# Both loops of a four-block transformer kernel written out, and the row maxima of a self attention turned by one transpose per group

## The chip, the cores and the metric

The kernel runs on one core of a Trainium2 chip. Its time is device microseconds of one execution; the kernel before took 3842.86 us, the median of three runs (3840.98 to 3849.9). The core has five engines that run their own instruction lists and meet only through semaphores: TensorE (PE; the loading of its stationary operand is shown apart as PEld), VectorE (DVE), ScalarE (ACT), GpSimd (POOL) and SyncE (SP), which here only issues DMAs.

## The reference

Four blocks follow each other on an input `x` of 4 batches x 1024 tokens x 256 features. The first is a mixture of experts; the other three are a transformer block, a block with modulated layer norms, and a cross attention alone. Attentions have 16 heads of 16 features; the context of a cross attention is 77 tokens. Cut to what matters (each self attention and each cross attention has this form):

```
def _L0(x, ...):                      # experts
    nx = _layer_norm(x, g, b)
    weights = softmax(nx @ Wq @ (bank @ Wk).T * H ** -0.5)
    combined = concat([nx, weights @ (bank @ Wv), anchor])
    h = silu(einsum('btc,ecr->bter', combined, e_w1) + e_b1)
    routed = sum((einsum('bter,erh->bteh', h, e_w2) + e_b2) * softmax(combined @ router_W + router_b))
    return x + sigmoid(...) * (routed @ out_w + out_b)
def mha(x, ctx, ...):
    scores = einsum('bqhd,bkhd->bhqk', q, k) / sqrt(HD)     # masked in one cross attention
    attn = softmax(scores, axis=-1)
    return einsum('bhqk,bkhd->bqhd', attn, v) @ wo + bo
def _L1(x): x += mha(ln(x), ln(x)) + t_sa; x += mha(ln(x), context, mask) + t_ca; x += gelu mlp(ln(x)) + t_mlp
def _L2(x): the same with modulated norms and gates, without a mask
def _L3(x): x + cross attention of modulated norms
```

Two self attentions (1024 queries on 1024 keys) per batch are thus in it, eight in all.

## The kernel before

**Loops.** After a prologue the program has two loops of four passes, one pass per batch: "experts" (L0, some 143 us a pass) and "blocks" (L1 to L3, some 800 us a pass). Each engine has its own loop instruction and body (`Fori`; experts: PE line 782, ACT 1240, DVE 1510, POOL 1774; blocks: SP 603, PE 911, ACT 1309, DVE 1631, POOL 1791). In "blocks" all engines walk one list of steps, `PASS`, which `pass_schedule()` writes out by hand for the modules L1sa, L1ca, L1mlp, L2sa, L2ca, L2mlp, L3ca; an engine issues its part of each step in the list's order. A wait names the steps that it needs; class `Marks` counts the semaphores' increments and `upto` turns the steps into a threshold. In a loop the threshold is `it * total + n`, with `it` a register, so a register addition stands ahead of most waits.

**A self attention** works on eight groups (g, n): four heads by 512 queries each. Exp needs each row's maximum first, so scores are computed twice:

- A(g, n, t, j), 16 per group: PE multiplies 128 queries with 1024 keys into two PSUM banks (two matmuls, `ps<-ks,qs` in the profile), and DVE reduces them to two half maxima, negated (line 1716, tile `mxh`).
- both(g, n): DVE takes the smaller of the two halves into `mx` (line 1725): for each of the four 128-query blocks t, four columns, one for each head.
- M(g, n): PE transposes `mx`, block by block (line 1061), into four PSUM rows of 512; ACT copies them to `mrow` (line 1381); SP moves them by two DMAs (line 628, in `stack_maxima`) into the spare rows of the stacked queries `qs`.
- S(g, n, kt, j): PE computes the scores the other way round, 128 keys x 512 queries for a head, the maximum being subtracted by that spare row (`ps<-qs,ks` in the profile). The first S of a group waits for the DMAs' semaphore `maxima_stacked`. ACT takes exp (line 1397) into `probs`.
- PV, or its two halves PVh and PV: the value products of a unit (g, n, kt), four heads in column tiles, two units behind the scores.

The list puts 20 A ahead of the first S; then each of the 64 units takes about two A along, as long as there are some. M(0, 0) comes one A into the next group, the other M four A into it, and the scores of that group start about two units behind M. A cross attention has M as well (twice, with transposes of 16 columns, copies of 16 x 512 and two DMAs each), and is not touched. The matmuls share line 671, a helper.

Of the kernel before, what the change touches and what calls it, by code (L numbers as in the profile page):

```python
# [37 lines left out]
NH = N // HALF  # L38
TPH = HALF // P
HEADS, HD = 16, 16  # L40
GH = 4
# [9 lines left out]
MAXROW = 32  # L51
# [22 lines left out]
class Marks:  # L74
# [3 lines left out]
    def __init__(self, known=None):  # L78
        self.known, self.count, self.at, self.bank = known, {}, {}, {}
        self.start, self.total = {}, {}  # L80

    def add(self, sem, step=None, by=1):

        self.count[sem.name] = self.count.get(sem.name, 0) + by
        if step is not None:
            assert (sem.name, step) not in self.at, step
            self.at[sem.name, step] = self.count[sem.name]
        return by

    def open(self, loop):  # L90

        self.before = dict(self.count)
        for name, n in self.count.items():
            self.start.setdefault((loop, name), n)

    def close(self, loop):
        for name, n in self.count.items():
            body = n - self.before.get(name, 0)
            if body:
                self.total[loop, name] = body  # L100
                self.count[name] += (B - 1) * body

    def upto(self, loop, it, sem, steps):

        if self.known is None:
            return it + 1
        k = self.known
        n = max([k.at[sem.name, step] for step in steps] or [k.start[loop, sem.name]])
        total = k.total.get((loop, sem.name), 0)
        return it * total + n if total else n  # L110

    def put(self, step, bank):
        self.bank[step] = bank

    def where(self, step):
        return 0 if self.known is None else self.known.bank[step]

# [3 lines left out]
KIND = dict(MODULES)  # L121
# [180 lines left out]
def stacked(e, lo, hi):  # L302

    return slice(STACK * e + lo, STACK * e + hi)
# [40 lines left out]
def build(nc, T, M):  # L345
    ctx = ExitStack()
    with ctx:
# [17 lines left out]
        qs = place("qs", [P, PAIRS, N], F32R)  # L365
# [67 lines left out]
        mrow = place("mrow", [P, N], offset=at[0] - 4 * N)  # L433
# [17 lines left out]
        ident = place("ident", [P, P])  # L451
# [11 lines left out]
        small = place("small", [P, 128])  # L463
# [6 lines left out]
        mx = place("mx", [P, 2, TPH, HEADS])  # L470
        mxh = place("mxh", [P, 2, TPH, 2, 2, 2])
# [22 lines left out]
        ps = ctx.enter_context(nc.psum_tensor("ps", [P, 8, HALF], F32))  # L494
# [16 lines left out]
        maxima_stacked = [[sem(f"maxima_{g}_{n}_stacked") for n in range(NH)] for g in range(GROUPS)]  # L511
# [32 lines left out]
        LOADED = 16  # L544
# [23 lines left out]
        def _(sp):  # L568
# [31 lines left out]
            for k, n in enumerate(("wq", "wk", "wv", "wo")):  # L600
                sp.dma_start(w256(0, k), wide(T[f"L1_sa_{n}"])).then_inc(slot_loaded[0], M.add(slot_loaded[0], ("L1sa", k), LOADED))
            M.open("blocks")
            with sp.Fori(0, B) as it:
                def upto(sem, *steps):
# [17 lines left out]
                def stack_maxima(tag):  # L622

                    for g, n in [(g, n) for g in range(GROUPS) for n in range(NH)] if KIND[tag] == "self" else [(0, 0), (0, 1)]:
                        z, w, _, step = maxima_of(tag, g, n)
                        sp.wait_ge(act_done, upto(act_done, (tag,) + step))
                        for e in range(2):
                            sp.dma_start(qs[stacked(e, MAXROW, MAXROW + 1), 2 * g:2 * g + w // 2, n * HALF:(n + 1) * HALF].bitcast(F32),
                                         mrow[e:w:2, z * HALF:(z + 1) * HALF]
                                         ).then_inc(maxima_stacked[g][n], M.add(maxima_stacked[g][n], (tag, e), LOADED))  # L630

# [29 lines left out]
                stack_maxima("L3ca")  # L661
            M.close("blocks")


        @block.tensor
        def _(pe):
            owner = {}
# [112 lines left out]
            ins.then_inc(mm_done, M.add(mm_done, "mods"))  # L780
            M.open("experts")
            with pe.Fori(0, B) as it:
                def upto(sem, *steps):
# [117 lines left out]
                turn(upto, "ln0")  # L901
            M.close("experts")


            owner.clear()
            TAIL = {("OT", (GROUPS - 1, NH - 1)): 0, ("aT", (NH - 1, 0)): 1, ("aT", (NH - 1, 1)): 0, ("o", (2,)): 1, ("o", (3,)): 0}
            rings = {"small": 0, "single": 0, "wide": 0}
            used, USED = [0] * 7, [0] * 7
            asked = {t: 0 for t in KIND}
            M.open("blocks")  # L910
            with pe.Fori(0, B) as it:
                def upto(sem, *steps):
# [3 lines left out]
                for name in PASS:  # L916
# [135 lines left out]
                    elif kind == "M":  # L1052
# [6 lines left out]
                        pe.wait_ge(dve_done, upto(dve_done, last, *dve_was))  # L1059
                        for t in range(TPH):  # L1060
                            ins = pe.transpose(ps[0:w, a, t * P:(t + 1) * P], mx[:, z, t, 0:w], ident[:])
                    elif kind == "S":
# [94 lines left out]
                    ins.then_inc(mm_done, M.add(mm_done, name))  # L1157
            M.close("blocks")


        @block.scalar
        def _(act):
# [74 lines left out]
            for n in range(NH):  # L1237
                affine_split(before, "pre", lambda c: col("L0_ln_gamma", c), lambda c: col("L0_ln_beta", c), n)
            M.open("experts")
            with act.Fori(0, B) as it:  # L1240
                def upto(sem, *steps):
# [47 lines left out]
                store(upto, it, 1)  # L1289
            M.close("experts")  # L1290

# [15 lines left out]
            GELU = {"L1mlp": (ACT.Gelu, "L1_b1"), "L2mlp": (ACT.Gelu_apprx_tanh, "L2_fc1_b")}  # L1307
            M.open("blocks")
            with act.Fori(0, B) as it:
                def upto(sem, *steps):  # L1310
                    return M.upto("blocks", it, sem, steps)

                for name in PASS:
# [61 lines left out]
                    elif kind == "M":  # L1375
# [41 lines left out]
                    elif kind == "out":  # L1417
# [3 lines left out]
                                      x[:, 2 * t2:2 * t2 + 2, :]).then_inc(out_stored[t2], M.add(out_stored[t2], "out", LOADED))  # L1421
            M.close("blocks")
            for t2 in range(4):
# [5 lines left out]
        def _(dve):  # L1429
# [78 lines left out]

            M.open("experts")
            with dve.Fori(0, B) as it:  # L1510
                def upto(sem, *steps):
# [87 lines left out]
                for kind, n, e in EXPERT_ORDER:  # L1599
# [23 lines left out]
            M.close("experts")  # L1623

# [4 lines left out]
            dve.memset(v[:], 1.0)  # L1629
            M.open("blocks")  # L1630
            with dve.Fori(0, B) as it:
                def upto(sem, *steps):
# [3 lines left out]
                for name in PASS:  # L1636
# [81 lines left out]
                    elif kind == "both":  # L1718
# [14 lines left out]
                    elif kind == "OT":  # L1733
# [11 lines left out]
                        turned.append((tag, "tok", g, n))  # L1745
            M.close("blocks")


        @block.gpsimd
        def _(pool):  # L1750
# [20 lines left out]
            for n in range(NH):  # L1771
                split_tokens(before, "pre", hTl0, n)
            M.open("experts")
            with pool.Fori(0, B) as it:
# [12 lines left out]
                for n in range(NH):  # L1787
                    split_tokens(upto, "ln0", hTl0, n)
            M.close("experts")
            M.open("blocks")  # L1790
            with pool.Fori(0, B) as it:
                def upto(sem, *steps):
                    return M.upto("blocks", it, sem, steps)

                for name in PASS:
# [37 lines left out]
                    elif kind == "P":  # L1833
# [6 lines left out]
                                           ).then_inc(pool_done, M.add(pool_done, name))  # L1840
            M.close("blocks")

# [58 lines left out]
```

## Time and profile before

| | |
|---|---|
| median of three runs | 3842.86 us |
| profiled execution, its own time | 3843.73 us |
| its span | 3841.8 us |
| mean granted clock of TensorE | 0.961 |
| instructions | 70740 |

The profile is of one execution of the program. Busy times are sums over an engine's instructions; register, branch, semaphore and DMA-issuing instructions do not count as busy. A name such as `qs<-mrow` is the tile written and the tile read. A row's `[0.41 <-DVE mx L1725]` is the idle time of that engine ahead of it and the instruction that ended it; "issue" there means that the engine waited for nothing that the profile shows. PEclk 1.00 is TensorE's full clock of 2.4 GHz.

### The profile page before, as it was taken

How to read it: one execution, taken by the hardware profiler on the slowest of the kernel's cores; microseconds unless marked ns; L12 is line 12 of the kernel's file. 1: busy time of each engine (PE TensorE's matmuls, PEld its weight loads, DVE VectorE, ACT ScalarE, POOL GpSimd, SP SyncE). 2: the span in 40 equal slices, each digit the busy share in tenths (PEclk: the TensorE clock that was granted, in tenths of full speed). 3: DMA queues.
4: the chain of work that ended last, by engine and by line, in shares of the span. 5: the costliest groups of instructions: out<-in, count | busy, mean ns of one | idle time of the engine just before them, and what ended most of it. 6: DMA issues, size and time to landing. Idle time of an engine off the chain costs nothing.

```text
span 3841.8 us, 70740 instructions
## 1 busy us (share of the span) xinstructions
PE 3485.2 (91%) x22481; PEld 2047.1 (53%) x22481; DVE 2221.3 (58%) x3509; ACT 2354.1 (61%) x4074; POOL 832.7 (22%) x546
## 2 busy tenths in 40 slices
PE   8999998998999888988998889989988899899988
PEld 6777765435644654446435644465446443564455
DVE  3324324875486547943875559536945487538654
ACT  2333334786577646874785558765875578657764
POOL 0322323003400511024003410051024100340051
PEclk8989989999999999999999999999999899999999
DMA  4001002000000001001000010000000100000000
GB/s 172 7 28 33 6 28 87 2 13 24 27 2 2 24 21 37 2 24 38 2 2 13 13 56 2 24 23 16 2 13 12 56 2 13 24 27 2 2 19 17
DMA packets 71606, 87.65 MB, mean 23 GB/s; under 512 B 11055, under 2 KB 60786, under 8 KB 71158
## 3 DMA queue, kind: packets, MB, share of 16 engines
q1 hardware_dynamic: 46310, 63.23, 5.0%
q10 hardware_dynamic: 24976, 20.15, 1.7%
q8 instruction: 201, 3.29, 0.4%
q14 instruction: 119, 0.97, 0.1%
HBM read 72.49 MB, written 9.56 MB: 21 GB/s over the span
## 4 chain that ended last, share of the span: by engine, by line
issue 70%; POOL 15%; PE 11%; DVE 3%; ACT 1%; POOLq 0%; DMA 0%; SPq 0%; DVEq 0%; ACTq 0%
PE ps L671 10%; POOL hidl L1785 3%; POOL hidl L1821 3%; POOL x L1812 2%; DVE ctxk L1665 2%; POOL ql L1839 1%; POOL hTl L1761 1%; POOL small L1754 1%; POOL W2l L1832 1%; POOL W2h L1830 1%; POOL W1h L1830 1%; POOL kl L1839 1%; PE ps L1112 1%; DVE ow L1731 0%; PE ps L978 0%
## 5 line engine op out<-in xcount | busy, mean ns | idle before, releaser
L1397 ACT ACTIVATE probs<-ps 128x512 f32<-128x512 f32 (+1 forms) x2176 | 1220.8, 636 | 281.4 <-PE ps L671 229.1
L1716 DVE TENSOR_REDUCE mxh<-ps 128x2 f32<-128x1024 f32 x1024 | 1213.5, 1221 | 173.9 <-PE ps L671 168.0
L671 PE MATMUL ps<-probs,v 128*32 128x256 f32 (+2 forms) x7616 | 727.5, 454 | 6.3 <-ACT probs L1397 6.3
L671 PE MATMUL ps<-ks,qs 64*128 64x512 f32 x2048 | 482.7, 481 | 56.6 <-DVE mxh L1716 46.2
L1754 POOL TENSOR_TENSOR small<-small 128x4 f32<-128x4 f32 x66 | 67.9, 1029 | 2059.2 <-DVE small L1442 2059.2
L671 PE MATMUL ps<-qs,ks 64*128 64x512 f32 x2048 | 463.1, 428 | 0.3
L671 PEld LDWEIGHTS ps<-ks,qs 64*128 64x128 f32 x2048 | 190.9, 184 | 422.0 <-DVE mxh L1716 196.8
L671 PEld LDWEIGHTS ps<-qs,ks 64*128 64x128 f32 x2048 | 256.5, 186 | 187.6 <-ACT probs L1397 135.1
L671 PEld LDWEIGHTS ps<-probs,v 128*32 128x32 f32 (+1 forms) x7616 | 150.2, 108 | 271.3 <-ACT probs L1397 205.0
L671 PE MATMUL ps<-hT,slot 128*128 128x512 f32 x448 | 237.6, 664 | 20.9 <-ACT hT L1179 8.2
L1713 DVE TENSOR_REDUCE mx<-ps 128x4 f32<-128x312 f32 x384 | 166.0, 478 | 137.8 <-PE ps L671 135.3
L1365 ACT ACTIVATE qs<-ps,cols 128x512 fp32r<-128x512 f32 x288 | 180.6, 690 | 94.2 <-PE ps L671 93.8
L671 PE MATMUL ps<-slot,hT 128*128 128x256 f32 x896 | 218.6, 389 | 9.4 <-ACT hT L1408 9.4
L1785 POOL TENSOR_TENSOR hidl<-hid,hidh 128x512 fp32r<-128x512 f32 x96 | 127.3, 1328 | 355.4 <-ACT hid L1272 355.2
L1682 DVE TENSOR_TENSOR x<-x,ps 128x512 f32<-128x512 f32 x80 | 55.0, 688 | 253.5 <-PE ps L671 253.5
L671 PEld LDWEIGHTS ps<-slot,hT 128*128 128x128 f32 x896 | 164.5, 191 | 58.9 <-issue 24.0
L1741 DVE RECIPROCAL rc<-ps 128x16 f32<-128x16 f32 x160 | 41.1, 257 | 263.3 <-PE ps L1112 263.3
L1112 PE MATMUL ps<-ident,ow 128*128 128x128 f32 x640 | 104.0, 285 | 77.5 <-ACT ow L1403 43.8
L1269 ACT ACTIVATE hidh<-ps,cols 128x512 fp32r<-128x512 f32 x96 | 66.3, 691 | 162.1 <-PE ps L671 162.1
L1821 POOL TENSOR_TENSOR hidl<-hid,hidh 128x512 fp32r<-128x512 f32 x128 | 162.0, 1292 | 8.3 <-ACT hid L1415 5.9
L1839 POOL TENSOR_TENSOR ql<-whole,qh 128x512 fp32r<-128x512 f32 x80 | 101.8, 1272 | 272.9 <-ACT whole L1350 272.9
L978 PE MATMUL ps<-ident,tok 128*128 128x128 f32 x448 | 78.4, 313 | 85.1 <-DVE tok L1448 69.8
(218 smaller groups left out, 6033.2 us busy)
## 6 DMA issues: line engine op xcount, KB each, us to landing
slot<-in_L_w SPq DMA_DIRECT2D x8, 1024.0 KB, 9.8
slot<-in_L_fc_w SPq DMA_DIRECT2D x8, 1024.0 KB, 5.2
xin<-in_x ACTq DMA_DIRECT2D x5, 1024.0 KB, 5.9
x_after_block<-x ACTq DMA_DIRECT2D x20, 256.0 KB, 2.3
xin<-x_after_block SPq DMA_DIRECT2D x5, 1024.0 KB, 5.5
ew<-in_L_e_w SPq DMA_DIRECT2D x6, 768.0 KB, 14.3
x<-in_x ACTq DMA_DIRECT2D x4, 1024.0 KB, 7.2
out<-x ACTq DMA_DIRECT2D x16, 256.0 KB, 2.3
```

The source lines that it names most:

```text
L671: return pe.matmul(out, lhsT, rhs, start=start, stop=stop)
L978: ins = pe.transpose(ps[:, b, i * P:(i + 1) * P], tok[:, t, c * P:(c + 1) * P], ident[:])
L1112: ins = pe.transpose(ps[:, a, i * P:(i + 1) * P], ow[:, o:o + P], ident[:])
L1365: ins = act.activation(qs[:, pair, n * HALF:(n + 1) * HALF], ps[:, b, :], ACT.Identity, bias=qs_rows)
L1397: ins = act.activation(dst, src, ACT.Exp, scale=SCALE)
L1665: dve.tensor_scalar(ctxk[:], ctxk[:], mvc[:, 0:1], rstdc[:], ALU.subtract, ALU.mult).then_inc(dve_done, M.add(dve_done, "ctxn"))
L1713: dve.tensor_reduce(mx[:, z, t, j0:j0 + GH], ps[:, a, 0:GH * SP_].rearrange("p (j s) -> p j s", s=SP_), AX.X, ALU.max, negate=True).then_i ...
L1716: dve.tensor_reduce(mxh[:, z, t, j // 2, j % 2, :], ps[:, a:a + 2, :], AX.X, ALU.max, negate=True).then_inc(dve_done, M.add(dve_done, name))
L1754: pool.tensor_tensor(rstd[:, tt], ve[:, tt], nhalf[:, tt], ALU.pow).then_inc(pool_done, M.add(pool_done, (tag, "rstd", h)))
L1785: pool.tensor_tensor(hidl0[:, (E * n + e) % 2, m % 4, :], hid0[:, m % 4, :], hidh0[:, (E * n + e) % 2, m % 4, :].bitcast(F32), ALU.subtrac ...
L1821: pool.tensor_tensor(hidl[:, n, m, :], hid[:, n, m, :], hidh[:, n, m, :].bitcast(F32), ALU.subtract).then_inc(pool_done, M.add(pool_done, ...
L1839: pool.tensor_tensor(lo[:, c, part], whole[:, whole_of(name)[0], 0:kn], hi[:, c, part].bitcast(F32), ALU.subtract).then_inc(pool_done, M.a ...
```

## The change

Both loops are written out: each engine's list holds the four passes one after another, `Marks.passes` yields `it` as a number, and every threshold is a constant. TensorE's bookkeeping of PSUM banks starts afresh at each pass, as it did in the loop's body. In the self attentions the minimum is written in the order (head, query block) into 16 columns side by side, one transpose turns them into 16 rows of 128, ACT copies 16 x 128, and SP issues four DMAs, one for each head (four rows of 128 each into 512 of the spare row), in place of two. The value products in two halves stay as they are. The core of the diff, in this order: `Marks`; a loop's head (SP's here; the others alike, and the closing `M.close` goes); SP's `stack_maxima`, whose old form stays for a cross attention; TensorE's M, likewise; ScalarE's M; VectorE's both.

```
+    def passes(self, loop):
+        for it in range(B):
+            self.now = (loop, it)
+            for name, n in self.count.items():
+                self.start.setdefault((loop, it, name), n)
+            yield it
+        self.now = None
     def upto(self, loop, it, sem, steps):
...
-        n = max([k.at[sem.name, step] for step in steps] or [k.start[loop, sem.name]])
-        total = k.total.get((loop, sem.name), 0)
-        return it * total + n if total else n
+        if not steps:
+            return k.start[loop, it, sem.name]
+        return max(k.at[sem.name, (loop, it) if (sem.name, (loop, it), step) in k.at else None, step] for step in steps)
...
-            M.open("blocks")
-            with sp.Fori(0, B) as it:
+            for it in M.passes("blocks"):
...
-                        for e in range(2):
-                            sp.dma_start(qs[stacked(e, MAXROW, MAXROW + 1), 2 * g:2 * g + w // 2, n * HALF:(n + 1) * HALF].bitcast(F32),
-                                         mrow[e:w:2, z * HALF:(z + 1) * HALF]
+                            for j in range(GH):
+                                sp.dma_start(qs[stacked(j % 2, MAXROW, MAXROW + 1), 2 * g + j // 2, n * HALF:(n + 1) * HALF].bitcast(F32),
+                                             mrow[TPH * j:TPH * (j + 1), z * HALF:z * HALF + P]
...
-                        for t in range(TPH):
-                            ins = pe.transpose(ps[0:w, a, t * P:(t + 1) * P], mx[:, z, t, 0:w], ident[:])
+                            ins = pe.transpose(ps[0:TPH * GH, a, 0:P], mx[:, z, 0, :], ident[:])
...
-                        act.activation(mrow[0:w, z * HALF:(z + 1) * HALF], ps[0:w, M.where(name), :], ACT.Copy
+                        k, m = (w, HALF) if cross else (TPH * GH, P)
+                        act.activation(mrow[0:k, z * HALF:z * HALF + m], ps[0:k, M.where(name), 0:m], ACT.Copy
...
-                        dve.tensor_tensor(mx[:, z, :, 0:GH].rearrange("p t (c e) -> p t c e", e=2), mxh[:, z, :, :, 0, :], mxh[:, z, :, :, 1, :], ALU.min
+                        dve.tensor_tensor(mx[:, z, 0, :].rearrange("p (c e t) -> p t c e", t=TPH, e=2), mxh[:, z, :, :, 0, :], mxh[:, z, :, :, 1, :], ALU.min
```

## Rows read from the trace of the kernel before

**Rows 1.** The page, busy time of each engine over the span.
```profile
PE 3485.2 (91%) x22481; PEld 2047.1 (53%) x22481; DVE 2221.3 (58%) x3509; ACT 2354.1 (61%) x4074; POOL 832.7 (22%) x546
```
**Rows 2.** Windows of the first attention: us; PE, PEld, DVE, ACT, POOL busy; PEclk, DMA, GB/s.
```profile
766.53:788.40 21.87, 21.36 (x196) 9.13 (x200) 19.83 (x20) 18.14 (x34) 0.00 (x0) 1.00 0.01 1
...
832.00:855.34 23.34, 21.21 (x156) 7.65 (x154) 11.37 (x12) 17.36 (x34) 0.00 (x0) 0.93 0.15 46
```
**Rows 3.** Timeline at an M among scores: start, us, engine, line, operation, tiles, form.
```profile
760.10 0.50 PE L671 MATMUL ps<-ks,qs 64*128 64x512 f32 x2
...
760.53 0.60 PE L1061 MATMUL ps<-ident,mx 128*4 128x128 f32 x4
...
761.49 0.64 PE L671 MATMUL ps<-probs,v 128*32 128x256 f32 x8
...
761.78 1.18 SPq L628 DMA_DIRECT2D qs<-mrow  x2
...
762.06 0.18 PEld L671 LDWEIGHTS ps<-ks,qs 64*128 64x128 f32 x2 [0.41 <-DVE mxh L1716]
```
**Rows 4.** Timeline behind it: a score pair without M, and that group's first scores.
```profile
764.53 0.50 PE L671 MATMUL ps<-ks,qs 64*128 64x512 f32 x2
...
765.20 0.64 PE L671 MATMUL ps<-probs,v 128*32 128x256 f32 x8
...
765.87 0.25 PEld L671 LDWEIGHTS ps<-qs,ks 64*128 64x128 f32 x2
```
**Rows 5.** Groups by line and form: count | busy us, mean ns | idle before, releaser.
```profile
L1061 PE MATMUL ps<-ident,mx 128*4 128x128 f32 x256 | 39.1, 276 | 16.8 <-DVE mx L1725 16.8
L1381 ACT ACTIVATE mrow<-ps 4x512 f32<-4x512 f32 x64 | 37.6, 588 | 44.7 <-PE ps L1061 44.7
L1371 ACT ACTIVATE kz<-ps,cols 64x78 fp32r<-64x78 f32 x80 | 25.8, 323 | 10.3 <-PE ps L671 9.1
L1061 PE MATMUL ps<-ident,mx 128*16 128x128 f32 x96 | 14.5, 274 | 13.2 <-DVE mx L1713 13.2
```
**Rows 6.** Timeline of the lead of the first attention, from M(0, 0) on.
```profile
688.74 0.60 PE L1061 MATMUL ps<-ident,mx 128*4 128x128 f32 x4 [0.41 <-DVE mx L1725]
689.38 0.59 ACT L1381 ACTIVATE mrow<-ps 4x512 f32<-4x512 f32 x1 [0.40 <-PE ps L1061]
689.99 1.33 SPq L628 DMA_DIRECT2D qs<-mrow  x2
...
692.60 0.41 PEld L671 LDWEIGHTS ps<-qs,ks 64*128 64x128 f32 x2 [0.39 <-issue]
```
**Rows 7.** One line's instructions, SP's issues: ns least/median/most, first to last; waits.
```profile
L628 SPq DMA_DIRECT2D qs<-mrow x176: 558/575/712, 690.0 to 3810.0; - x176
```
**Rows 8.** Timeline at the first and third turn of the blocks' loop.
```profile
1438.37 0.43 DVE L1432 BATCH_NORM_STATS2 small<-xin 128x6 f32<-128x256 f32 x1 [2.47 <-issue]
...
3040.59 0.75 DVE L1432 BATCH_NORM_STATS2 small<-xin 128x6 f32<-128x256 f32 x2 [2.32 <-issue]
...
1442.74 2.30 PE L978 MATMUL ps<-ident,tok 128*128 128x128 f32 x8 [7.56 <-DVE tok L1448]
```
**Rows 9.** TensorE's branches (blocks, experts), a line of additions, and the experts' turn.
```profile
L911 PEldq COMPARE_BRANCH  x4: 82/4157/4370, 1431.7 to 3834.7; - x4
...
L782 PEldq COMPARE_BRANCH  x4: 83/218/248, 197.4 to 627.5; - x4
...
L1073 PEldq ALU_OP  x2132: 32/32/32, 692.4 to 3820.4; - x194
...
347.13 0.71 PE L671 MATMUL ps<-a,whole 128*128 128x81 f32 x2 [4.34 <-ACT whole L1189]
```
**Rows 10.** Windows of the first and the seventh attention, and one tail; columns as above.
```profile
693.13:722.84 29.71, 26.05 (x193) 13.52 (x196) 23.57 (x22) 19.45 (x37) 0.00 (x0) 1.00 0.01 1
3094.78:3127.16 32.38, 28.73 (x193) 14.10 (x196) 24.08 (x23) 19.44 (x37) 0.00 (x0) 0.89 0.01 1
...
3236.26:3258.11 21.85, 19.63 (x156) 7.27 (x156) 11.38 (x12) 17.24 (x35) 0.00 (x0) 1.00 0.17 50
```

More of the change, by code:

```diff
@@ L79, in __init__ @@
         self.known, self.count, self.at, self.bank = known, {}, {}, {}
-        self.start, self.total = {}, {}
+        self.start, self.now = {}, None
     def add(self, sem, step=None, by=1):
@@ L85, in add @@
         if step is not None:
-            assert (sem.name, step) not in self.at, step
-            self.at[sem.name, step] = self.count[sem.name]
-        return by
[L90 to L101, printed above, removed]
+            assert (sem.name, self.now, step) not in self.at, step
+            self.at[sem.name, self.now, step] = self.count[sem.name]
+        return by
+    def passes(self, loop):
[5 more added lines that the diff above has]
+        self.now = None
     def upto(self, loop, it, sem, steps):
@@ L107, in upto @@
         k = self.known
-        n = max([k.at[sem.name, step] for step in steps] or [k.start[loop, sem.name]])
-        total = k.total.get((loop, sem.name), 0)
-        return it * total + n if total else n
+        if not steps:
+            return k.start[loop, it, sem.name]
+        return max(k.at[sem.name, (loop, it) if (sem.name, (loop, it), step) in k.at else None, step] for step in steps)
     def put(self, step, bank):
-        self.bank[step] = bank
+        self.bank[self.now, step] = bank
     def where(self, step):
-        return 0 if self.known is None else self.known.bank[step]
+        return 0 if self.known is None else self.known.bank[self.now, step]
 MODULES = [("L1sa", "self"), ("L1ca", "cross"), ("L1mlp", "mlp"), ("L2sa", "self"), ("L2ca", "cross"), ("L2mlp", "mlp"),
@@ L626, in stack_maxima @@
                         sp.wait_ge(act_done, upto(act_done, (tag,) + step))
-                        for e in range(2):
-                            sp.dma_start(qs[stacked(e, MAXROW, MAXROW + 1), 2 * g:2 * g + w // 2, n * HALF:(n + 1) * HALF].bitcast(F32),
-                                         mrow[e:w:2, z * HALF:(z + 1) * HALF]
-                                         ).then_inc(maxima_stacked[g][n], M.add(maxima_stacked[g][n], (tag, e), LOADED))
+                        if KIND[tag] == "cross":
+                            for e in range(2):
+                                sp.dma_start(qs[stacked(e, MAXROW, MAXROW + 1), 2 * g:2 * g + w // 2, n * HALF:(n + 1) * HALF].bitcast(F32),
+                                             mrow[e:w:2, z * HALF:(z + 1) * HALF]
+                                             ).then_inc(maxima_stacked[g][n], M.add(maxima_stacked[g][n], (tag, e), LOADED))
+                        else:
+                            for j in range(GH):
+                                sp.dma_start(qs[stacked(j % 2, MAXROW, MAXROW + 1), 2 * g + j // 2, n * HALF:(n + 1) * HALF].bitcast(F32),
+                                             mrow[TPH * j:TPH * (j + 1), z * HALF:z * HALF + P]
+                                             ).then_inc(maxima_stacked[g][n], M.add(maxima_stacked[g][n], (tag, j - GH + 2), LOADED))
                 stack_maxima("L1sa")
@@ L661, in _ @@
                 stack_maxima("L3ca")
-            M.close("blocks")
         @block.tensor
@@ L780, in _ @@
             ins.then_inc(mm_done, M.add(mm_done, "mods"))
-            M.open("experts")
-            with pe.Fori(0, B) as it:
+            for it in M.passes("experts"):
                 def upto(sem, *steps):
@@ L901, in _ @@
                 turn(upto, "ln0")
-            M.close("experts")
-            owner.clear()
             TAIL = {("OT", (GROUPS - 1, NH - 1)): 0, ("aT", (NH - 1, 0)): 1, ("aT", (NH - 1, 1)): 0, ("o", (2,)): 1, ("o", (3,)): 0}
[L907 to L911, printed above, removed]
+            USED = [0] * 7
+            for it in M.passes("blocks"):
+                owner.clear()
+                rings = {"small": 0, "single": 0, "wide": 0}
+                used = [0] * 7
+                asked = {t: 0 for t in KIND}
                 def upto(sem, *steps):
@@ L1059, in _ @@
                         pe.wait_ge(dve_done, upto(dve_done, last, *dve_was))
-                        for t in range(TPH):
-                            ins = pe.transpose(ps[0:w, a, t * P:(t + 1) * P], mx[:, z, t, 0:w], ident[:])
+                        if cross:
+                            for t in range(TPH):
+                                ins = pe.transpose(ps[0:w, a, t * P:(t + 1) * P], mx[:, z, t, 0:w], ident[:])
+                        else:
+                            ins = pe.transpose(ps[0:TPH * GH, a, 0:P], mx[:, z, 0, :], ident[:])
                     elif kind == "S":
@@ L1157, in _ @@
                     ins.then_inc(mm_done, M.add(mm_done, name))
-            M.close("blocks")
         @block.scalar
@@ L1238, in _ @@
                 affine_split(before, "pre", lambda c: col("L0_ln_gamma", c), lambda c: col("L0_ln_beta", c), n)
-            M.open("experts")
-            with act.Fori(0, B) as it:
+            for it in M.passes("experts"):
                 def upto(sem, *steps):
@@ L1289, in _ @@
                 store(upto, it, 1)
-            M.close("experts")
             act.wait_ge(xin_loaded, (B + 1) * LOADED)
@@ L1307, in _ @@
             GELU = {"L1mlp": (ACT.Gelu, "L1_b1"), "L2mlp": (ACT.Gelu_apprx_tanh, "L2_fc1_b")}
-            M.open("blocks")
-            with act.Fori(0, B) as it:
+            for it in M.passes("blocks"):
                 def upto(sem, *steps):
@@ L1421, in _ @@
                                       x[:, 2 * t2:2 * t2 + 2, :]).then_inc(out_stored[t2], M.add(out_stored[t2], "out", LOADED))
-            M.close("blocks")
             for t2 in range(4):
@@ L1507, in _ @@
             ins.then_inc(dve_done, M.add(dve_done, "mods"))
-            M.open("experts")
-            with dve.Fori(0, B) as it:
+            for it in M.passes("experts"):
                 def upto(sem, *steps):
@@ L1622, in _ @@
                         start(1)
-            M.close("experts")
             dve.wait_ge(mm_done, M.upto("blocks", 0, mm_done, ()))
@@ L1629, in _ @@
             dve.memset(v[:], 1.0)
-            M.open("blocks")
-            with dve.Fori(0, B) as it:
+            for it in M.passes("blocks"):
                 def upto(sem, *steps):
@@ L1745, in _ @@
                         turned.append((tag, "tok", g, n))
-            M.close("blocks")
         @block.gpsimd
@@ L1772, in _ @@
                 split_tokens(before, "pre", hTl0, n)
-            M.open("experts")
-            with pool.Fori(0, B) as it:
+            for it in M.passes("experts"):
                 def upto(sem, *steps):
@@ L1788, in _ @@
                     split_tokens(upto, "ln0", hTl0, n)
-            M.close("experts")
-            M.open("blocks")
-            with pool.Fori(0, B) as it:
+            for it in M.passes("blocks"):
                 def upto(sem, *steps):
@@ L1840, in _ @@
                                            ).then_inc(pool_done, M.add(pool_done, name))
-            M.close("blocks")
 _OUT = (B, N, D)
```

## The prediction

> **What bounds the kernel now.** I read the busy shares first. TensorE is busy 3485 of the 3841.8 us of the span, VectorE and ScalarE hardly two thirds of that [rows 1]. A share over the whole span hides stages, so next come windows of the self attentions, of which there are eight (two per pass, four passes) and which make up most of the run. Look at the stretch of eight units in their middle [rows 2]: of 21.87 us TensorE works 21.36, VectorE 19.83, ScalarE 18.14, at the full clock of 2.4 GHz (granted clock 1.00). An instruction fewer on TensorE is time saved there; one fewer on the others is not, as long as they keep their 2.0 and 3.7 us of room. In the tail of an attention (832.00 to 855.34 us [rows 2]) no row maxima are left to take and VectorE is idle half of the time; the change has little there. The timeline then tells what one M (the transposes of a group's maxima) costs in the bound stretch, and where its result is waited for; the rows of the DMA issue, of the loops' ends and of the register instructions give the rest.
>
> The profiled execution took 3843.73 us (span 3841.8), 0.87 above the median of the runs, 3842.86. I sum against the 3843.73 and take 0.87 off at the end.
>
> **a) Three transposes fewer per M.** From the first matmul of a score pair to the value products behind it are 761.49 − 760.10 = 1.39 us where an M lies between [rows 3], and 765.20 − 764.53 = 0.67 where none does [rows 4]. An M with four transposes thus costs 0.72. The four take 0.60 from the first start to the last end and 0.276 each [rows 3, 5], so their starts are (0.60 − 0.276)/3 = 0.108 apart, and with one transpose 3 × 0.108 = 0.325 goes. There are 64 M (256 transposes of 4 columns [rows 5], four each). In each attention the first lies ahead of the first scores, where TensorE waits; the other seven stand among scores and value products. 56 × 0.325 = −18.2 us. Bounds: nothing, if something else sets the pace there (a rival below), and 0.72 − 0.276 = 0.44 each, −24.9, if the transpose's own start-up were all that stayed. A transpose of 16 columns in place of 4 costs the same: 274 against 276 ns [rows 5]. I take −18.2, the spacing that the row itself shows.
>
> The copy on ScalarE falls from 4 x 512 (588 ns) to 16 x 128. The nearest row is a copy of 64 x 78 at 323 ns [rows 5]; I take 0.32, so 0.27 less. ScalarE isn't the bound in the bound stretch, so there it only makes the bank free earlier. VectorE's minimum writes the same 16 numbers in another order: I take nothing, since VectorE has 2.0 us of room in eight units [rows 2], and even 0.1 us on it would hide there.
>
> **b) Four DMAs instead of two.** SP issues one in 0.575 us (the median [rows 7]); two take 1.18 us with the gap in a later group [rows 3] and 1.33 in the first lead [rows 6], so a further one starts 0.61 to 0.76 behind the one before it. I take 0.62, near the row that repeats in the later groups, so two put the last landing back by 1.24 (with 0.76 it would be 0.28 more, 2 us over the eight leads). Bounds: 0.575 each (issue alone) and 1.31 each (the whole 2.61 us from the first issue, 689.99, to the first scores' weight load, 692.60 [rows 6], halved, as if each landed after the other).
>
> Ahead of an attention this is on the path: M(0,0) at 688.74, copy, two issues, then the scores' weights at 692.60 with nothing but the issue itself named as what held them [rows 6]; the landing is the last thing to come. There −0.325 (transposes) − 0.27 (copy) + 1.24 = +0.64, eight times: **+5.2 us** (bounds, −0.6 + 2 × 0.575 = +0.55, or 4.4; and −0.6 + 2.62 = +2.0, or 16).
>
> In the other 56 groups the first issue is at 761.78 [rows 3] and the scores that need it load at 765.87 [rows 4], 4.09 later, where 2.61 does: 1.48 of room. Afterwards the copy is 0.27 shorter, and the issue and the scores both come 0.325 earlier; 1.48 + 0.27 − 1.24 = 0.51 is left. So no wait: 0. What covers the DMAs is the two units of TensorE work between M and the scores; without it each group would lose what the lead loses.
>
> The bytes per DMA halve (4 KB to 2 KB). I give nothing for it. The Trainium skill (DMA: Bandwidth & Descriptors, "Anatomy of one DMA — SWDGE (gpsimd) path") says that about 2.0 us of a transfer are fixed, whatever its size; with it the smaller transfers land no sooner and term b stays +5.2. No row of before shows this queue with another small size, so it isn't shown here.
>
> SP has no other work between these issues, and what stands behind them in its queue are weight loads for later modules, each of which waits for a far later step; four issues of 0.6 in an interval of some 22 us don't delay them.
>
> **c) Loops written out.** At the end of a pass of the loop over blocks VectorE stands 2.47, 2.41 (the second, not shown) and 2.32 us with no releaser named but "issue", and then starts the statistics of the next pass [rows 8]; TensorE has finished its own branch (4.16 to 4.37 us, the last pass, which falls through, 0.08 [rows 9]) and waits 7.56 us for VectorE's normalised tokens [rows 8]. So VectorE's branch is on the path and TensorE's isn't. Three turns: 2.47 + 2.41 + 2.32 = 7.20; of an ordinary start I leave 0.05 each: **−7.0 us**. Late next is the chain itself: statistics, tokens, TensorE's transposes. ScalarE's and TensorE's branches both end within it. Bounds: 0, and 3 × 4.37 = −13 if TensorE's were what counted.
>
> In the loop over experts the branch takes 0.22 us [rows 9], and TensorE waits 4.34 us for ScalarE's `whole` after it [rows 9]: 0.
>
> With constants as thresholds the register additions ahead of waits go. They run ahead of the engine's work and only count where an addition comes between a release and the weights it lets go. The likeliest lines have 2132 of them at 32 ns [rows 9]: 68 us if every one counted. But in the bound stretch TensorE's idle time in all is 0.51 of 21.87 us [rows 2], which over the eight attentions (8 × 8 such stretches) is 33 us for every cause, and most of these gaps name a ScalarE or VectorE release. I take 0.032 at one wait per unit, 64 units: **−2 us**, bounds 0 and −15 (about half of the 33).
>
> **Sum:** −18.2 + 5.2 − 7.0 − 2 = −22.0. 3843.73 − 22.0 = 3821.7; less 0.87: 3821 us.
>
> **The rivals.** *1. M's saving isn't cashed.* If the next scores wait for exp or for a bank anyway, TensorE is only idle sooner. For it: VectorE lies 2.0 and ScalarE 3.7 us under the stretch [rows 2], little room. Against it: the matmuls of A, M and the value products follow each other with no named wait [rows 3], and the one weight load that waits for VectorE there, 0.41 us, does so beside matmuls: TensorE's idle time is 0.51 us in eight units [rows 2]. Then +5.2 − 7.0 − 2 = −4: 3839.
>
> *2. The four DMAs land one after another (slower).* Place: SP's queue between M and S. Price: 1.31 us for each further one, the upper bound above. The lead gives +2.0 × 8 = +16; in the 56 others the room of 1.48 + 0.27 = 1.75 is passed by 2.62 − 1.75 = 0.87, +49; with −18.2 − 7.0 − 2 that makes +38: 3881. With d per DMA, −27.2 + 8 (2d − 0.6) + 56 (2d − 1.75) is above +7.7 from d = 1.08 us on. Against it: the two of before start 0.61 to 0.76 apart, which the issue by itself accounts for [rows 7]. A rule of the skill speaks for it: the Trainium skill (DMA: Bandwidth & Descriptors, "Rules for kernel authors") says of two transfers to disjoint partition halves "Don't bother — they serialize". Whether that holds for 2 KB pieces no row of before shows.
>
> *3. The clock.* In the seventh attention the stretch behind the lead ran at a granted 0.89 and took 32.38 us, in the first at 1.00 and 29.71 [rows 10]; TensorE had been waiting before it. A longer wait in the lead could put all others there: +2.7 × 7 = +19, 3840. The other way, tails ran at 0.93 in 23.34 us [rows 2] and once at 1.00 in 21.85 [rows 10]; if seven went to 1.00, −1.5 × 7 = −10: 3811.
>
> *4. Registers count for more.* The −15 in place of −2: 3808.
>
> *5. Written-out code stalls as a branch does.* Code four times as long has to come from somewhere: if the start of each pass still stood as VectorE's turn does, the 7.0 would stay, and each of three turns of the experts' loop would cost TensorE's 4.2 us [rows 9] that it hasn't now: −15.0 + 12.6 = −2.4, 3840. Against it: a pass over the blocks is some 800 us of straight code already, and in the stretch of [rows 2] TensorE's idle time leaves no place for such a stall.
>
> **How the numbers follow.** Forecast 0.61 (its own range 3813 to 3830: a at −24.9 with b at +4.4, and half of a's gain); rival 1 0.09, rival 2 0.06, rival 3 0.04 for the dearer and 0.07 for the cheaper clock, rival 4 0.09, rival 5 0.04. The range 3804 to 3840 takes in rivals 1, 3, 4 and 5 and leaves out rival 2 and what the sizes of the others may be off by, some 0.15. A measurement of this kernel can tell 0.2%, 7.7 us, from no change. Faster by more: 0.61 + 0.07 + 0.09 = 0.77; within: 0.09 + 0.04 + 0.04 = 0.17; slower: 0.06.
>
> **What would show it.** One transpose of 16 columns per M, and about 1.07 us from the score pair to the value products around it: a. The eight units of [rows 2] in about 21.5 us: a is cashed. The first scores' weights some 3.2 us after the first of four issues, and no wait on `qs<-mrow` later in the attention: b; a named wait of the scores for that DMA in every group is rival 2. VectorE's idle time ahead of the statistics under 0.2 us at the turns of a pass: c; over 2 us, rival 5. Granted clocks in the stretches of [rows 10] tell rival 3. The prediction is wrong if M became cheaper by 0.3 us and the stretch no shorter, or if the path at a turn of a pass was TensorE's and not VectorE's.

## The result and the profile after

The changed kernel took 3801.09 us, the median of four executions (3793.29 to 3812.11); before took 3841.92 in the runs beside them. The ratio is 0.9902, 95% interval 0.9877 to 0.9928. The forecast was 3821, range 3804 to 3840: the sign was right, the gain about 38 us where 22 were forecast. The median lies 3 us below the range, which the interval (3794.7 to 3814.3) reaches into. The profiled execution took 3808.84 us.

The page of the changed kernel, busy time of each engine over the span of 3807.1 us, against [rows 1]:

```profile
PE 3435.5 (90%) x22289; PEld 2018.6 (53%) x22289; DVE 2225.9 (58%) x3509; ACT 2328.3 (61%) x4071; POOL 830.8 (22%) x546
```

TensorE lost 192 instructions, three for each of 64 M, and 50 us of busy time. Three transposes of 0.11 us each, 64 times, are 21 of it; the other 29 have to be looked for.

The same stretch of eight units as in [rows 2], then the tail of the first attention, then two passes over the experts (columns as there):

```profile
752.77:774.15 21.38, 20.95 (x193) 8.92 (x197) 19.80 (x20) 17.93 (x35) 0.00 (x0) 1.00 0.01 2
816.94:841.13 24.19, 21.85 (x153) 7.47 (x152) 11.38 (x12) 17.16 (x35) 0.00 (x0) 0.86 0.14 45
303.82:445.66 141.84, 136.83 (x684) 103.77 (x683) 49.08 (x111) 48.16 (x87) 38.32 (x30) 0.94 0.08 24
445.66:583.66 138.00, 132.99 (x684) 102.33 (x683) 52.23 (x111) 47.94 (x87) 38.84 (x30) 0.96 0.08 24
```

Eight units went from 21.87 to 21.38 at the full clock, with three instructions fewer on TensorE. The tail, whose work differs by the three transposes of its one M alone, got dearer: 24.19 at a granted clock of 0.86, against 23.34 at 0.93 in [rows 2]. The experts' passes, whose instructions are unchanged, took 141.84 and 138.00 us. The same pass before (the next took 143.37 as well):

```profile
310.21:453.58 143.37, 138.19 (x684) 104.75 (x683) 49.18 (x110) 48.45 (x87) 38.58 (x30) 0.93 0.07 23
```

The number of TensorE's instructions is the same (684), its busy time is 1.4 and 5.2 us less, and the granted clock is higher: that is the clock, not the code; the two passes of the changed kernel, with equal code, differ by 3.84 us as well. From the first to the last of TensorE's instructions the four passes took 568.98 us before and 555.23 after: 13.8 us in this execution, where the prediction had 0. TensorE's busy time in them is 13 us less, nearly half of the 29.

The timeline at an M of the changed kernel, without the weight loads, against [rows 3]:

```profile
746.64 0.50 PE L671 MATMUL ps<-ks,qs 64*128 64x512 f32 x2
747.07 0.28 PE L1063 MATMUL ps<-ident,mx 128*16 128x128 f32 x1
747.28 0.53 PE L671 MATMUL ps<-qs,ks 64*128 64x512 f32 x2
747.39 0.27 ACT L1380 ACTIVATE mrow<-ps 16x128 f32<-16x128 f32 x1
747.68 2.42 SPq L629 DMA_DIRECT2D qs<-mrow  x4
747.74 0.64 PE L671 MATMUL ps<-probs,v 128*32 128x256 f32 x8
```

From the score pair to the value products are 1.10 us, where 1.39 were. The copy takes 0.27 in place of 0.59. The four issues take 2.42, 0.62 for each further one.

The lead of the first attention, against [rows 6], and the turn of the first pass over the blocks, against [rows 8]:

```profile
676.14 0.27 PE L1063 MATMUL ps<-ident,mx 128*16 128x128 f32 x1 [0.42 <-DVE mx L1720]
...
676.74 2.53 SPq L629 DMA_DIRECT2D qs<-mrow  x4
...
680.38 0.26 PEld L671 LDWEIGHTS ps<-qs,ks 64*128 64x128 f32 x2 [0.91 <-DMA qs<-mrow]
...
1421.62 0.69 DVE L1677 TENSOR_TENSOR x<-x,ps 128x512 f32<-128x512 f32 x1 [1.04 <-PE ps L671]
1422.23 1.40 DVE L1430 BATCH_NORM_STATS2 small<-xin 128x6 f32<-128x256 f32 x4
...
1426.63 0.71 PE L977 MATMUL ps<-ident,tok 128*128 128x128 f32 x2 [5.05 <-DVE tok L1446]
```

From M(0, 0) to the first scores' weights are 4.24 us where 3.86 were (over the eight attentions 4.15 in the mean, where 3.79 were). At the turn, VectorE's statistics follow its last addition with no idle time named; TensorE waits 5.05 us there, not 7.56.

### The profile page after: what moved, and what is told of

Same layout as the page of the kernel before. It is cut to its first block, busy times and chain, and to the rows that moved or that the text cites. A ratio compares the mean times of both kernels' runs of the same rounds, so it can differ in the third digit from the quotient of the medians.

```text
span 3807.1 us, 59346 instructions
## 1 busy us (share of the span) xinstructions
PE 3435.5 (90%) x22289; PEld 2018.6 (53%) x22289; DVE 2225.9 (58%) x3509; ACT 2328.3 (61%) x4071; POOL 830.8 (22%) x546
## 4 chain that ended last, share of the span: by engine, by line
PE 74%; DVE 13%; ACT 9%; issue 2%; POOL 2%; DMA 0%; SPq 0%; ACTq 0%; DVEq 0%; POOLq 0%
PE ps L671 69%; ACT probs L1396 5%; DVE mxh L1711 5%; PE ps L1114 3%; DVE ctxk L1660 2%; DVE ow L1726 1%; PE ps L977 1%; DVE tok L1446 1%; DVE small L1430 1%; DVE x L1677 1%; DVE mx L1708 1%; POOL hidl L1812 1%; ACT ow L1402 1%; POOL small L1748 1%; ACT qs L1363 1%
## 5 line engine op out<-in xcount | busy, mean ns | idle before, releaser
L671 PE MATMUL ps<-hT,slot 128*128 128x512 f32 x448 | 232.5, 652 | 21.7 <-issue 8.5
```

The costliest lines, as they stand in the source:

```text
L671: return pe.matmul(out, lhsT, rhs, start=start, stop=stop)
```

## The experiments

Executions of one kernel lie 14 to 39 us apart, so a single difference of medians says little. What orders them is the clock. Call half-clock time 2 x (1 - mean granted clock) x span: the time at 1.2 in place of 2.4 GHz. Over all 146 executions of these ten kernels and of before, one line fits with a remainder of 2.0 us (standard deviation): time = a kernel's own part + 0.465 us (+-0.01) for each us of half-clock time. So each kernel has two numbers, its own part (below, against before, +-1) and its half-clock time.

| kernel | executions | mean us | half-clock us | own part |
|---|---|---|---|---|
| before | 58 | 3839.7 | 297 | 0 |
| changed, first time | 4 | 3801.9 | 262 | -21.9 |
| changed, once more | 6 | 3802.3 | 262 | -21.5 |
| M alone | 12 | 3830.4 | 305 | -13.2 |
| both loops written out alone | 11 | 3842.2 | 329 | -12.5 |
| experts' loop written out alone | 12 | 3842.2 | 305 | -1.6 |
| changed, experts as a loop | 6 | 3803.7 | 265 | -21.3 |
| changed, two DMAs | 6 | 3814.9 | 304 | -28.2 |
| changed, eight DMAs | 6 | 3910.7 | 321 | +59.9 |
| two DMAs, TensorE kept at work | 6 | 3792.9 | 243 | -21.7 |
| changed, pass later (4) | 8 | 3823.7 | 298 | -16.7 |
| changed, pass later (8) | 11 | 3822.7 | 290 | -13.9 |

Both sets of executions of the changed kernel together have an own part of -21.6. (The expectations were written with the fit of the runs then there: 0.455 and 298 or 299.)

**M alone.** The kernel before, with the maxima's part of the diff only and the loops as they were.

```
-            for it in M.passes("blocks"):
+            with pe.Fori(0, B) as it:
```

> The kernel before with its loops, and only the maxima changed: one transpose of 16 columns, a copy of 16 x 128, four DMAs. Theory 1 (M alone makes the stretch shorter, all of the 0.45 us that eight units lost with the whole change): eight units in 21.42 us, and 56 x -0.45 + 8 x 0.6 = -20 us against before, ratio 0.9947. Theory 2 (M saves the 0.325 that the spacing of the transposes says, the rest is the register additions): eight units in 21.54, -18.2 + 5.2 = -13 us, ratio 0.9966. Theory 3 (the clock is what moved): the stretch as in one of these, but the time off by more than 5 us from -13 to -20, with the total of the stretches at half clock changed by twice that.

Ratio 0.9976 (0.9959 to 0.9993). Own part -13.2: theory 2, the spacing of the transposes, at -13. The stretch of eight units is this:

```profile
762.19:783.66 21.47, 20.97 (x193) 8.93 (x196) 19.82 (x20) 17.92 (x34) 0.00 (x0) 1.00 0.01 3
```

The window is 0.40 shorter than in [rows 2], but single windows differ by some 0.1. Taken from one M to the next, over the five middle groups of each of the eight attentions (all at the full clock), a group took 21.82 us before and 21.52 here: the gain is 0.30. 305 us at half clock in place of 297 gave 4 back.

**Both loops written out, M as before.**

```
-                            ins = pe.transpose(ps[0:TPH * GH, a, 0:P], mx[:, z, 0, :], ident[:])
+                            ins = pe.transpose(ps[0:w, a, t * P:(t + 1) * P], mx[:, z, t, 0:w], ident[:])
```

> Both loops written out with constant thresholds, the maxima as before (four transposes, two DMAs). Forecast's terms: -7.0 at the three turns of the blocks, -2 for registers, 0 in the experts: -9 us, ratio 0.9977, eight units in 21.87 - 0.03. Theory 2 (registers hold the rest of the stretch's gain): eight units in 21.75 and -7 - 7 = -14 us. Theory 3 (writing out shifts the stretches at half clock, above all in the experts' passes, which took 13 us less in the profile of the changed kernel): -20 us or more, with fewer 10 us stretches at half clock in the experts' passes.

Ratio 1.0011 (0.9994 to 1.0028): no gain in the time. Yet the own part is -12.5, more than the forecast's -9, and the half-clock time 329, the most of all these kernels: 32 x 0.465 = 15 us ate it. Its eight units:

```profile
752.68:774.37 21.69, 21.27 (x196) 9.09 (x200) 19.81 (x20) 18.10 (x35) 0.00 (x0) 1.00 0.01 2
```

With all 196 instructions still there a group is 0.12 shorter than before's, 21.70 from one M to the next: what went from between them is the register additions (12996 in the trace of before over all engines, none here). With both changes a group takes 21.40, so in the groups the two parts add up: -0.30, -0.12 and -0.42. The -20 of theory 3 did not come, although this profile too has the shorter experts' passes (142.1, 137.8 and 141.8 us from the start of one to the next).

**The experts' loop alone written out.**

```
-            M.open("experts")
-            with pe.Fori(0, B) as it:
+            for it in M.passes("experts"):
```

> Only the loop over the experts written out; the loop over the blocks and the maxima as before. Forecast: 0 us, ratio 1.000, since TensorE waits 4.3 us for ScalarE at the turn. Theory 3 (the clock's stretches in the experts' passes move when the passes are written out): the experts' four passes 5 to 13 us shorter, without any instruction being shorter at the full clock. If it is the time at which a pass starts and not the code that moves them, this kernel's executions spread as the changed kernel's did (19 us between the ends).

Ratio 1.0009 (0.9992 to 1.0026), own part -1.6: next to nothing, as forecast. Its profiled execution had the shorter experts' passes (137.9 and 141.8 us), and its time was no shorter; its executions lay 25 us apart. **The changed kernel with the experts as a loop** is the other half of that:

> The changed kernel with the loop over the experts kept as a loop: blocks written out, maxima changed. Own part (time less 0.455 us per us at half clock): as the changed kernel, -21 us against before (the experts' loop was worth -1). If the fewer us at half clock of the changed kernel (262 against 298) come from the experts' passes being written out: about 285 to 298 here, 3812 to 3818 us. If they come from the blocks alone: 262, 3802 us.

0.9906 (0.9887 to 0.9925), 265 us at half clock, 3804: by the totals the loop over the experts has no part in the result. In the one profiled execution its experts' passes took 143 us each again, and there was less half clock behind them.

**Two DMAs for four.** Rows of two heads lie side by side in `mrow`, so one DMA can fill both spare rows.

```
-                            for j in range(GH):
-                                sp.dma_start(qs[stacked(j % 2, MAXROW, MAXROW + 1), 2 * g + j // 2, ...], mrow[TPH * j:TPH * (j + 1), ...])
+                            for c in range(2):
+                                sp.dma_start(qs[MAXROW:MAXROW + STACK + 1:STACK, 2 * g + c, ...], mrow[2 * TPH * c:2 * TPH * (c + 1), ...])
```

> The changed kernel with two DMAs instead of four per group: each takes the rows of two heads (8 x 128) into the two spare rows. By term b (each issue puts the last landing 0.62 us back, and only the lead is on the path): -1.24 us in each of eight leads, -10 us against the changed kernel, the first scores' weights 2.6 us after the first issue (with four it was 3.6), no change in the stretch of eight units. If the landing and not the issue sets the wait (bytes or descriptors), the weights come 3 us or more after the first issue and -5 us or less.

Own part -6.6 against the changed kernel, where -10 was expected; the time was longer (3814.9), by 42 us more at half clock. The lead of the second attention shows what came late next:

```profile
1030.25 1.11 SPq L629 DMA_DIRECT2D qs<-mrow  x2
...
1032.79 0.50 PE L671 MATMUL ps<-ks,qs 64*128 64x512 f32 x2 [1.19 <-DVE mxh L1711]
1032.89 0.31 PEld L671 LDWEIGHTS ps<-qs,ks 64*128 64x128 f32 x2
```

The weights go 2.64 us after the first issue, behind a pair of maxima's scores that waited 1.19 us for VectorE and stands ahead of them in TensorE's list. That pair, not the DMA, ends the lead now; of the 1.24 us per lead 0.8 are worth something. That the 2.64 meets the 2.6 expected is therefore luck.

**Eight DMAs.**

```
-                            for j in range(GH):
+                            for i in range(2 * GH):
+                                j, q = i // 2, i % 2
+                                sp.dma_start(qs[..., n * HALF + q * 2 * P:n * HALF + (q + 1) * 2 * P], mrow[2 * i:2 * i + 2, ...])
```

> The changed kernel with eight DMAs per group (two rows of 128 each) in place of four: the price of a further DMA, and of the room that is left. Term b (0.62 us each by the issue): the first scores of the lead 2.48 us later, eight times, +20; in the steady groups the landing was 3.48 us after the first issue and the scores went at 4.43, 0.95 of room, so 2.48 - 0.95 = 1.5 us of wait on the DMA in six groups of each attention, +73; sum +93 us, ratio to the changed kernel 1.024. Rival 2 (each lands behind the other, 1.31 us): 5.2 us in the lead and 4.3 in the groups, +248 us. If the room were larger than the trace says: +20 only.

Own part +81.5 against the changed kernel, with 93 expected and 248 under rival 2. The waits of TensorE's weight loads for that DMA, in the changed kernel and with eight (the line's view: who waited for it, us, times; then the row of the waits: us, times, most):

```profile
L629 SPq DMA_DIRECT2D qs<-mrow x256: 572/573/687, 676.7 to 3573.6; - x128
...
  PEld ps L671: 6.6, 8
```

```profile
PEld ps L672 <- DMA qs<-mrow: 90.9, 64, 3.4
```

With four only the eight leads wait, 0.8 us each; with eight every group does. A further DMA costs its 0.60 us of issue, and the room in the steady groups, 0.95 us by the changed kernel's trace, is what the other 56 overran.

**The changed kernel once more.**

> The changed kernel once more, with more executions. Over all runs so far one line fits: time = a kernel's own part + 0.455 us for each us at half clock (299 us of half clock on average before). By it the change is worth -21.7 us at equal clock, and the four executions of the changed kernel had 262 us at half clock, 37 fewer. Theory 3 in its strong form (the change itself lowers the half-clock time for good): about 3801 us and 262 us again. In its weak form (the four executions fell well): about 3818 us with 299 us at half clock, own part still -21.7.

0.9900 (0.9869 to 0.9932); 262 us at half clock again, own part -21.5: half-clock time and time as in the strong form. Ten executions lie between 3792.8 and 3831.5 us, at 243 to 322 us of half clock.

**TensorE kept at work in waits.**

```
+            BESIDE = {"L1sa": 24, "L1mlp": 16, "L2mlp": 16}
+                                for _ in range(BESIDE[tag]):
+                                    pe.transpose(ps[:, b, 0:P], ident[:], ident[:])
```

> The kernel with two DMAs per group, and TensorE given transposes of the identity, which nothing reads, in four waits of each pass: 24 ahead of the first transposes of a pass, 16 ahead of those of each MLP, 10 ahead of the last group's M in each self attention. Theory (half clock follows TensorE's waits of 1.9 to 5 us): the half-clock stretches behind these places go, up to 98 of 304 us, and 0.455 x 98 = up to -44 us against the two-DMA kernel, own part unchanged. Rival (the stretches only move, or the work is too light to hold the clock): within 8 us of the two-DMA kernel, or later by what the transposes overrun the waits (0 to 2 us each, up to +40).

The numbers are transposes ahead of a module's first real ones; the ten ahead of the last M are a further edit of the same kind. Half clock 243 against 304: 61 of the hoped 98 us went, 28 us by the line; its own part rose by 6.5, and the time fell by 22 against two DMAs. At 0.9875 (0.9849 to 0.9900) it is the shortest of all, some 9 us under the changed kernel; the two intervals overlap. At the turn of the pass TensorE's rows are now

```profile
1412.66 2.81 PE L978 MATMUL ps<-ident 128*128 128x128 f32 x24 [0.87 <-DVE x L1686]
1416.75 1.51 PE L982 MATMUL ps<-ident,tok 128*128 128x128 f32 x6 [1.28 <-DVE tok L1455]
```

and at two of the three turns no half clock follows, while in the changed kernel the work behind this wait of 5.05 us ran at half clock:

```profile
1426.60:1433.40 6.80, 5.86 (x13) 3.08 (x14) 2.23 (x7) 1.55 (x2) 0.89 (x1) 0.50 0.94 324
```

In the two profiled executions the difference lies behind the experts' passes, where the transposes stand: up to 600 us either has 61 us at half clock, behind that this kernel has 164 and the one with two DMAs 229.

**The pass later.** VectorE repeats its first statistics four or eight times at the start of each pass.

```
+                            for i in range(4):
+                                dve.bn_stats(st[:, 0, :], xin[:, 0, :]).then_inc(dve_done, M.add(dve_done, ("later", i)))
+                                dve.wait_ge(dve_done, upto(dve_done, ("later", i)))
```

> The changed kernel with four more statistics instructions of VectorE, each repeated on the same tokens with its own wait, at the start of each pass over the blocks: the pass's first transposes come some 1.5 us later, nothing else changes. Own part: 4 x 1.5 = +6 us, 3808 us if the clock stays as it was (262 us at half clock). Theory (where the stretches at half clock fall is set by the times at which TensorE's waits come, not by what the change does to the work): the total at half clock moves by more than 15 us either way, and the time by more than 7 us from 3808.

> As the run with four more statistics instructions, with eight: the pass starts 3 us later. Own part +12, 3814 us if the clock stays. Theory as there: the total at half clock off 262 us by more than 15, and not in the same way as with four; if the longer wait at the start of a pass alone made more half clock, both would have more, and this one the most.

With four, TensorE's waits at the turns are 1.85 us longer (+7 in all), own part +5; but the half-clock time went from 262 to 298 and the time to 3823.7, 22 us up. With eight (3.7 us longer each), own part +8, and 290 us: less half clock than with four. The totals moved by as much as the theory asked for, but the profiles don't bear out its reason. The added instructions first run behind the experts' passes; up to 600 us there has been none. Yet the clock differs there already (the changed kernel, with four, with eight):

```profile
0.00:600.00 600.00, 570.71 (x2827) 434.57 (x2828) 215.12 (x478) 198.17 (x355) 154.10 (x124) 0.94 0.14 44
...
0.00:600.00 600.00, 571.04 (x2752) 430.12 (x2753) 206.15 (x467) 195.71 (x349) 149.66 (x121) 0.92 0.13 44
...
0.00:600.00 600.00, 570.52 (x2749) 429.67 (x2750) 205.65 (x465) 195.72 (x349) 148.44 (x121) 0.92 0.13 44
```

That is 68, 96 and 96 us at half clock; behind 600 us it is 210, 210 and 213. Against this profile of the changed kernel the whole difference lies ahead of the later start, against that of its second set of executions (61 and 182) half of it. So a later start is not shown to be what moves the clock.

## Why the prediction was right, and where its size was off

By equal clock the change is worth -21.6 us; the sum was -22.0. The mechanism of each term held. That the sums meet so closely is luck in part: the register term was some 6 us short, and the parts, run apart, give 4 us more than both together. Term by term:

- **a, three transposes fewer:** 0.325 forecast, 0.29 from score pair to value products, 0.30 a group. Rival 1 (the saving isn't cashed) is out, since the stretch got shorter by it. VectorE's room fell from 2.0 to 1.6 us. One reading was wrong: in the tail [rows 2] some maxima are still taken, and the eighth M stands there behind a wait for VectorE, so 48 of the 56 M stand in the bound stretch. What the eight others save these runs don't tell apart. The eighth M of the first attention before:

```profile
844.64 0.67 PE L1061 MATMUL ps<-ident,mx 128*4 128x128 f32 x4 [1.63 <-DVE mx L1725]
```

- **b, four DMAs:** in the lead +0.64 forecast. With M alone it is +0.59 in the mean of the eight leads (3.79 to 4.38 us from M to the first scores' weights), so the term was right. With both changes it is +0.36 (to 4.15): the register additions ahead of these weights go too, and the loops alone give -0.18 (to 3.61). The first lead with M alone (4.42 us), then with the loops alone (3.67 us):

```profile
684.70 0.28 PE L1070 MATMUL ps<-ident,mx 128*16 128x128 f32 x1 [0.41 <-DVE mx L1735]
...
689.12 0.41 PEld L677 LDWEIGHTS ps<-qs,ks 64*128 64x128 f32 x2 [1.12 <-issue]
...
675.72 0.60 PE L1054 MATMUL ps<-ident,mx 128*4 128x128 f32 x4 [0.40 <-DVE mx L1710]
...
679.39 0.26 PEld L665 LDWEIGHTS ps<-qs,ks 64*128 64x128 f32 x2
```

In the steady groups no wait came: 0 as forecast, with room of 0.95 instead of 0.51. The mark that the prediction gave, 3.2 us from the first issue, didn't follow from its own sum (2.61 + 1.24); 3.64 was measured. M alone, a and b together, gave -13.2 for a forecast of -13.0. Rival 2 is out: a further DMA costs its issue.
- **c, the turns:** VectorE's 2.47 us went whole, and TensorE's waits at the three turns fell by 2.51, 2.45 and 2.36 us (7.56, 7.50 and 7.41 to 5.05); -7.0 was right. At the experts' turns TensorE waits 4.24 us for 4.34, as good as the 0 forecast. So rival 5 is out.
- **c, registers:** mis-sized and miscounted. The forecast was -2, at 0.032 for one wait in each of 64 units; but 64 units are one attention, eight have 512, and the rule as it stands gives -16, beyond its own bound of -15. Written out alone, a group is 0.12 us shorter, over 64 groups some -8, and the leads gain 0.2 each on top. That is less than one addition for each unit on the path, and some four times the term.
- The parts alone sum to -25.7, both together to -21.6. In the groups, which need no line, they do add up (-0.30, -0.12 and -0.42), so the 4 us lie elsewhere or in the line; these runs don't tell, and the own part of a kernel far from the middle of the line may be off by some of it.

What the sum lacked is the clock: 34 us fewer at half clock, 0.465 x 34 = -16 us. That makes -21.6 - 16 = -38 out of the -22. Rival 3 named the clock and priced its tail at -10, but the place was another: in the profiled execution four of the eight tails ran at the full clock, where two did before, and three fell to about 0.85, where none did, while the experts' passes gave 13.8 us. That it is the clock is shown by these passes (equal instructions, 143.37 against 138.00 us) and by the line through the executions. What moves it is shown in one place: work given to TensorE in its waits lowers it behind them. Else it stays open. M alone and the loops alone, with 305 and 329 us, got none of the 16 us; shorter experts' passes alone don't bring it, since the profiles of the two kernels that only write loops out have them too; and the runs with a later pass lose it, but in good part ahead of their own edit. Why the changed kernel has 262 us the runs don't tell. The prediction had no term for it, so these 16 us of gain are luck.

## What to carry to other kernels

Compare kernels at equal clock first: regress the executions' times on their time at the lower clock, or small gains drown (here -12.5 us at equal clock showed as no change). Sum on the engine that bounds a stretch; count register additions between its instructions as part of it. And where a bound engine waits some us at each turn, work of no use in that wait can be worth as much as the edit itself (here 22 us). Before an edit is called the cause of a shift in the clock, look whether the shift lies behind it in the program.

## What was not expected of the hardware

Half clock also comes where TensorE does not wait. In the middle of an experts' pass of the kernel before it is busy throughout at half clock, and was busy 9.88 of the 10.20 us ahead at the full one:

```profile
223.90:234.10 10.20, 9.88 (x61) 8.22 (x60) 1.10 (x6) 1.08 (x2) 0.00 (x0) 1.00 0.00 0
234.10:244.30 10.20, 10.20 (x17) 5.02 (x15) 9.77 (x17) 6.48 (x10) 5.32 (x4) 0.50 0.04 8
```

In the changed kernel that stretch of work ran at the full clock in two of the four passes. And a DMA of 8 rows x 128 into two partitions was issued in 0.495 us, one of 4 rows in 0.573.
